# Degree histogram of a graph layer split 128 by 49 instead of 64 by 98, and relations' rows of the last ten superblocks gathered whole

### What does this kernel compute?

```python
x = x + gnn(layernorm(x), [src, dst], edge_type)      # the graph layer
x = x + ffn(layernorm(x))                             # 8 experts, weights by a softmax
# gnn:
m = clifford_linear(h[src] * relation_emb[edge_type], msg_w, msg_b) * gate(relation) 
norm = max(deg_src[src] * deg_dst[dst], 1) ** -0.5    # deg_src: how often a node occurs in src
h_out = clifford_linear(h + segment_sum(m * norm, dst), upd_w, upd_b)
```

### What does the change do?

The node number is split as 128 * high + low: the weights of the histogram's matmul are the 128 low values, the moving operand the 49 high values, and the product is the 128 x 49 tile itself, so the fold goes away. Still 28 blocks are compared at a time. VectorE takes the layer norm statistics of the last 7 of the 49 tiles (`bn_stats`) halfway through the comparisons, and ScalarE those of the other 42. The ring of relations' rows becomes a ring of 45 blocks: superblocks 0 to 185 take three blocks in it, the last ten take four, and for these ten the one-hots, the matmuls of line 747 and the second product on VectorE go away.

```diff
-        oh_lo = [part(HB * LO // 2)... for i in range(2)]          # LO = 64
-        oh_hi = [part(HB * HI // 2)... for i in range(2)]          # HI = 2 * NT = 98
+        oh_lo = [part(HB * P // 2).bitcast(bf16).rearrange("p (c b) -> p c b", b=HB) for i in range(2)]
+        oh_hi = [part((HB * NT + 1) // 2).bitcast(bf16)[:, 0:HB * NT].rearrange("p (c b) -> p c b", b=HB) for i in range(2)]
...
                         for b in range(HB):
-                            last = pe.matmul(ps_bins, oh_lo[h][:, :, b], oh_hi[h][:, :, b],
+                            last = pe.matmul(ps_deg, oh_lo[h][:, :, b], oh_hi[h][:, :, b],
                                              start=False, stop=True, skip_group_check=True)
...
-                pe.wait_ge(deg_bins, 1)
-                pe.matmul(ps_deg, ident[0:LO, :], deg_lo[:, 0:HI:2], start=True, stop=False)
-                pe.matmul(ps_deg, half, deg_lo[:, 1:HI:2], start=False, stop=True).then_inc(deg_mm, 1)
...
-                for t in range(NT):
+                for t in range(XS):                                 # XS = 42
                     link(s_.activation(sq, xall[:, t, 0:D], ACT.Square, bias=mean[:, t:t + 1], ...
...
-                onehots(first, HIT)
-                dve.wait_ge(oh_used, 2 + 2 * HIT)
-                v.tensor_copy(deg_lo, ps_bins).then_inc(deg_bins, 1)
+                onehots(first, (first + HIT) // 2)
+                    for t in range(XN):                             # XN = 7
+                        last = v.bn_stats(xst[:, t, :], xall[:, XS + t, 0:D])
+                    link(last)
+                    for t in range(XN):
+                        last = v.bn_aggr(xmv[:, t, :], xst[:, t, :])
...
+                onehots((first + HIT) // 2, HIT)
...
+def ring(nsb, whole):
+    owner, at, place = [-1] * RB, 0, []                             # RB = 45
+    for j in range(nsb):
+        k = SB if j >= whole else GB                                # 4 or 3 blocks
+        at = 0 if at + k > RB else at
+        place.append((at, k, max(owner[at:at + k])))
+        owner[at:at + k] = [j] * k
+        at += k
+    return place
...
+                def gather_r(J):
+                    gather(rtab, rows(J), gr[J % NR], typ, J, PLACE[J][1])
...
-                    if not isinstance(J, int) or J + 1 < NSB:
+                    if not isinstance(J, int) or J + 1 < WHOLE:
                         rel_pe(J + 1, j + 1)
...
+                    cut = PLACE[J][1] * DX
+                    last = v.tensor_tensor(H[:, J % NH, 0:cut], H[:, J % NH, 0:cut], rows(J), ALU.mult)
+                    if J >= WHOLE:
+                        last.then_inc(prod, 1)
+                        return
```

More of the change, by code:

```diff
@@ L16 @@
 NH = 8
-NR = 15
+RB = 45
 GB = 3
@@ L50, in sizes @@
     assert n < nt * P
+    whole = ends[pairs[-1]] if pairs else nsb
     alike = [g for g in pairs if g + 2 in pairs and ends[g + 1] - ends[g] == step == ends[g + 2] - ends[g + 1]]
     loop = range(alike[0], alike[-1] + 1) if alike else range(0)
-    return nt, nsb, groups, ends, step, loop
+    return nt, nsb, groups, ends, step, loop, whole
+def ring(nsb, whole):
[7 more added lines that the diff above has]
+    return place
 def build(nc, a, out, n, e, nrel):
@@ L58, in build @@
     ALU, ACT, AX = mybir.AluOpType, mybir.ActivationFunctionType, mybir.AxisListType
-    NT, NSB, GROUPS, END, STEP, LOOP = sizes(n, e)
+    NT, NSB, GROUPS, END, STEP, LOOP, WHOLE = sizes(n, e)
+    PLACE = ring(NSB, WHOLE)
+    NR = RB // GB
     NG = len(GROUPS)
@@ L64, in build @@
     RT = nrel // 4
+    XC = 7 if NT % 7 == 0 else 1
+    XN = NT // XC
+    XD = (4 * XN + 6) // 7
+    XS = NT - XN if XC > 1 else NT
     T = 2 * P
     HB = max(h for h in range(1, 29) if NB % (2 * h) == 0)
-    LO, HI = 64, 2 * NT
-    IC = max(LO, HI)
     ds = bass.ds
@@ L72, in build @@
     span = [wide[g] + wide[g + 1] if g + 2 < NG else 512 for g in range(NG)]
-    early_r, early_h = min(NR, NSB), min(NH, NSB)
+    early_r, early_h = min([j for j in range(NSB) if PLACE[j][2] >= 0] + [NSB]), min(NH, NSB)
     burst = min(END[1], NSB - 1) if NG > 1 else 0
-    NTC = -(-NSB // TC)
+    NTC = -(-WHOLE // TC)
     RT_PARTS = ((0, RT // 16 * 16), (RT // 16 * 16, RT))
@@ L95, in build @@
         H = sb("H", [P, NH, SB * DX])
-        R = sb("R", [P, NR, GB * DX])
+        R = sb("R", [P, RB * DX])
         RH = sb("RH", [RT, 4, DX], f32r)
@@ L146, in build @@
         lg = sb("lg", [P, 2, NE])
-        Rflat = R[:, :, :].rearrange("p a b -> p (a b)")
+        Rflat = R[:, :]
         cut = [SB * DX, SB * DX + NB, SB * DX + NB + 2 * SB, SB * DX + NB + 3 * SB, SB * DX + NB + 3 * SB + SB * T]
@@ L160, in part @@
             return hflat[:, at[0] - words:at[0]]
[L162 to L166, removed]
+        oh_lo = [part(HB * P // 2).bitcast(bf16).rearrange("p (c b) -> p c b", b=HB) for i in range(2)]
+        iota_cb = part(HB * P // 2).bitcast(bf16).rearrange("p (c b) -> p c b", b=HB)
+        oh_hi = [part((HB * NT + 1) // 2).bitcast(bf16)[:, 0:HB * NT].rearrange("p (c b) -> p c b", b=HB) for i in range(2)]
+        dst_i = Rflat[:, 4 * D:4 * D + NB].bitcast(i32)
         lo_b = S[:, :, :, :].rearrange("p a b c -> p (a b c)")[:, 0:NB // 2].bitcast(bf16)
@@ L170, in build @@
         hi_i = hflat[:, NB:2 * NB].bitcast(i32)
-        assert 2 * NB <= oh_at + HB * HI // 2
+        assert 2 * NB <= HB * P
         rext = part(4 * DX).rearrange("p (k c) -> p k c", k=4)
@@ L178, in build @@
         ones0 = h2flat[0:1, 3 * D:3 * D + P]
-        half = hgB[0:LO, 0, 0:P]
-        deg_lo = hgB[0:LO, 0, P:P + HI]
         bo4 = carry[0:4 * NE, 1, 0, :]
@@ L190, in build @@
         sq = hgA[:, 0, :]
+        xst = hgB[:, 0, 0:6 * XN].rearrange("p (t c) -> p t c", c=6)
+        xmv = hgB[:, 0, 6 * XN:8 * XN].rearrange("p (t c) -> p t c", c=2)
         gbc = gwb[:, D:D + 1]
@@ L199, in build @@
         Yp = ctx.enter_context(nc.psum_tensor("y", [P, 2, 512], fp32))
-        ps_bins = Yp[0:LO, 0, 0:HI]
-        ps_deg = Yp[:, 0, 256:256 + NT]
+        ps_deg = Yp[:, 0, 0:NT]
         ps_base = Yp[:, 1, 0:NSB]
         ps_flag = Yp[0:1, 1, 256:256 + P]
-        XC = 7 if NT % 7 == 0 else 1
-        XN = NT // XC
-        XD = (4 * XN + 6) // 7
         HIT = NB // (2 * HB)
@@ L218, in build @@
         w2_zero, zeroed, dd_in, row_ready = (sem(x) for x in ("w2_column", "sums_zeroed", "dd_in", "row_ready"))
+        x_stats = sem("x_stats")
         nm_in, nm_ready = sem("nm_in"), sem("nm_ready")
-        deg_bins, deg_mm = sem("deg_bins"), sem("deg_mm")
         tb_ld = [sem(f"types_loaded{i}") for i in range(3)]
@@ L241, in build, with rows, gathered @@
         g_gath = [sem(f"g_gathered{g}") for g in range(NG)]
+        def rows(J):
+            return R[:, PLACE[J][0] * DX:(PLACE[J][0] + PLACE[J][1]) * DX]
+        def gathered(J):
+            return sum(16 * PLACE[j][1] for j in range(J % NR, J + 1, NR))
         class Ring:
@@ L331, in _ @@
                     if g + 3 < NTC:
-                        sp.wait_ge(oh_t, TC * (g + 1))
+                        sp.wait_ge(oh_t, min(TC * (g + 1), WHOLE))
                         load_types(g + 3)
@@ L357, in _ @@
                 pool.memset(ones0, 1.0)
-                pool.memset(half, 0.0)
                 pool.memset(ident[:, :], 0.0).then_inc(pool_own, 1)
@@ L364, in _ @@
                 pool.wait_ge(pool_own, 3)
-                pool.affine_select(out=half, in_=half, compare_op=ALU.not_equal, fill=1.0,
-                                   base=LO, pattern=[[-1, P]], channel_multiplier=1)
                 pool.affine_select(out=ident[:, :], in_=ident[:, :], compare_op=ALU.not_equal, fill=1.0,
@@ L382, in _, with gather, gather_h @@
                 pool.wait_ge(cl_ready, turned_signs)
-                def gather(tab, ring, sems, ix, J, slot, blocks):
+                def gather(tab, to, done, ix, J, blocks):
                     for b in range(blocks):
                         pool.indirect_dma_start(
-                            out=ring[:, slot, b * DX:(b + 1) * DX], out_offset=None, in_=tab,
-                            in_offset=bass.IndirectOffsetOnAxis(ap=ix[:, J * SB + b:J * SB + b + 1], axis=0)).then_inc(sems[slot], 16)
+                            out=to[:, b * DX:(b + 1) * DX], out_offset=None, in_=tab,
+                            in_offset=bass.IndirectOffsetOnAxis(ap=ix[:, J * SB + b:J * SB + b + 1], axis=0)).then_inc(done, 16)
+                def gather_h(J):
+                    gather(htab, H[:, J % NH, :], gh[J % NH], src, J, SB)
+                def gather_r(J):
+                    gather(rtab, rows(J), gr[J % NR], typ, J, PLACE[J][1])
                 pool.wait_ge(tab_r, 48)
@@ L392, in _ @@
                 for J in range(early_r):
-                    gather(rtab, R, gr, typ, J, J, GB)
+                    gather_r(J)
                 pool.wait_ge(dloc_done, 1)
@@ L399, in _ @@
                 for J in range(early_h):
-                    gather(htab, H, gh, src, J, J, SB)
```

(53 more changed lines are left out.)

### What did one profiled run look like?

How to read it: one execution, slowest core, us unless ns; L and a number is a source line. 1 busy time by engine, 2 the same in 40 slices (tenths; PEclk the granted TensorE clock), 3 DMA queues, 4 the chain that set the end, 5 groups by cost and what they waited for, 6 DMA issues and landing times.

```text
span 2030.2 us, 34715 instructions
## 1 busy us (share of the span) xinstructions
PE 1940.5 (96%) x13129; PEld 1766.1 (87%) x13130; DVE 897.1 (44%) x2024; ACT 678.7 (33%) x1384; POOL 1398.8 (69%) x1402
## 2 busy tenths in 40 slices
PE   5993998999999999999999999999999999999998
PEld 5992887888899899889989989988998998898888
DVE  4555544344444444444444444444444444444342
ACT  2802232233323323333333333333233233333445
POOL 3822777777777777777777777777777777777600
PEclk8555898999999999999999999999999999999999
DMA  7216543443444344344344434434434443444300
GB/s 235 82 29 198 184 120 105 122 121 99 125 121 122 106 122 119 104 125 122 104 125 120 120 104 121 121 104 123 122 107 119 123 120 104 121 120 113 88 12 6
DMA packets 96806, 231.47 MB, mean 114 GB/s; under 512 B 24617, under 2 KB 45351, under 8 KB 96729
## 3 DMA queue, kind: packets, MB, share of 16 engines
q0 software_dynamic: 65856, 182.73, 32.8%
q1 hardware_dynamic: 30058, 46.73, 7.2%
q10 hardware_dynamic: 815, 1.16, 0.2%
HBM read 217.08 MB, written 13.44 MB: 114 GB/s over the span
## 4 chain that ended last, share of the span: by engine, by line
PE 84%; POOL 9%; issue 3%; DMA 1%; DVE 1%; ACT 1%; SPq 0%; POOLq 0%; DVEq 0%
PE z L693 31%; PE y L723 16%; PE agg L738 15%; PE pr L747 8%; PE y L618 7%; POOL H L386 6%; PE y L669 3%; POOL R L386 3%; PE y L660 2%; PE z L645 1%; PE y L681 1%; PE y L661 1%; DMA H<-h_table,src 1%; DMA h_table<-big 1%; PE y L715 0%
## 5 line engine op out<-in xcount | busy, mean ns | idle before, releaser
L386 POOL DMA_INDIRECT H<-h_table,src x784 | 785.1, 1001 | 309.3 <-issue 235.4
L386 POOL DMA_INDIRECT R<-r_table,typ x588 | 601.7, 1023 | 202.5 <-issue 202.5
L548 ACT ACTIVATE h<-z,bns 128x256 f32<-128x256 f32 (+1 forms) x864 | 416.7, 539 | 903.1 <-PE z L693 900.7
L1069 DVE SCALAR_TENSOR_TENSOR acc<-y,wg,acc 128x256 f32<-128x256 f32 x392 | 173.4, 480 | 575.2 <-PE y L723 575.1
L738 PE MATMUL agg<-S,H 128*86 128x64 f32 x4704 | 397.9, 243 | 0.0
L738 PEld LDWEIGHTS agg<-S,H 128*86 128x86 f32 x4704 | 393.9, 160 | 0.1
L693 PE MATMUL z<-hT,big 128*128 128x256 f32 (+1 forms) x1728 | 386.3, 368 | 2.2 <-ACT h L548 2.2
L723 PE MATMUL y<-big,h 128*128 128x256 f32 x1568 | 378.2, 382 | 1.7 <-DVE lg L1032 1.6
L693 PE MATMUL z<-h,big 128*128 128x256 f32 (+1 forms) x1728 | 376.6, 361 | 0.4
L693 PEld LDWEIGHTS z<-h,big 128*128 128x128 f32 x1728 | 306.6, 192 | 36.2 <-ACT h L548 1.0
L723 PEld LDWEIGHTS y<-big,h 128*128 128x128 f32 x1568 | 292.0, 190 | 41.5 <-issue 1.9
(11 more groups left out here) (163 smaller groups left out, 990.9 us busy)
## 6 DMA issues: line engine op xcount, KB each, us to landing
H<-h_table,src POOLq DMA_INDIRECT x784, 2.8
tb<-in_typ_row SPq DMA_DIRECT2D x25, 448.0 KB
R<-r_table,typ POOLq DMA_INDIRECT x588, 2.8
h_table<-big SPq DMA_DIRECT2D x7, 910.0 KB, 8.3
big<-in_x SPq DMA_DIRECT2D x7, 896.0 KB, 10.9
big<-in_w SPq DMA_DIRECT2D x8, 768.0 KB, 4.4
acc<-in_x SPq DMA_DIRECT2D x22, 256.0 KB, 3.8
out<-acc SPq DMA_DIRECT2D x22, 256.0 KB
```

Source lines behind the costliest of these rows:

```text
L386: pool.indirect_dma_start(out=ring[:, slot, b * DX:(b + 1) * DX], out_offset=None, in_=tab, in_offset=bass.IndirectOffsetOnAxis(ap=ix[:, J ...
L548: last = s_.activation(o[:, m, 0:wide_], z_[:, m, 0:wide_], ACT.Relu, bias=bns[:, l, 1, c:c + 1], scale=bns[:, l, 0, c:c + 1])
L1069: last = v.scalar_tensor_tensor(out=acc[:, g % 3, t, :], in0=b[:, t * D:(t + 1) * D], scalar=wg[:, t, e_:e_ + 1], in1=acc[:, g % 3, t, :], ...
```

### How long did it take before?

| | |
|---|---|
| median of 3 runs | 2031.54 us (2031.03 to 2038.73) |
| the profiled execution | 2032.06 us, span 2030.2 us |
| busy | TensorE 96%, its weight loads 87%, GpSimd 69%, VectorE 44%, ScalarE 33% |
| chain that ended last, by engine | TensorE 84%, GpSimd 9%, issue 3%, DMA, VectorE and ScalarE 1% each |
| chain, lines of the change | 618 (histogram) 7%, 747 (relations by TensorE) 8% |

### Faster or slower?

The edit saved 2.9% of the run time.

The kernel after takes 1975.21 us (median of 4 runs, 1974.55 to 1975.34) against 2034.13 us (2031.03 to 2038.73) for the kernel before on the same chips: ratio 0.9708, 95% interval 0.9686 to 0.973, faster by 58.9 us. The profiled executions differ by 57.5 us (spans 2030.2 and 1972.7 us).

A forecast was written before the change was run, and what follows sets the result against it. The prediction took TensorE's weight loads and matmuls of the degree histogram, set by operand reading, to bound the kernel where the change acts first; 49 + 1.5 + 9.5 = 60 us saved gave 1971 us, range 1956 to 1996.

The forecast's parts named there:

- the histogram: Degree histogram on TensorE, 784 weight loads and matmuls: claimed to end near 112 us, 49 us earlier.
- the fold that goes away: After the histogram, the fold of two halves is removed: claimed to give 1.5 us.
- the last ten superblocks: At the end, where TensorE sets the time: ten superblocks lose their relation matmuls, 0.95 us each, 9.5 us.
- What bounded the histogram: TensorE's histogram blocks: operand reading, not the clock, sets 172 ns; if 98 moving columns set it, 49 cost about 86.
- The two ways to the other side: Histogram operands: strided weight columns set the interval, about 2155 us, or both operands' columns add up, near 2033 us.
- the strided weight columns set the interval: Rival in TensorE's histogram: 128 weight columns double it, kernel about 2155 us; slower was given 0.07.
- the columns of both operands add up: Rival in TensorE's histogram: 177 against 162 columns, gains only cancel, near 2033 us; same was given 0.06.
- VectorE as the next limit: In the histogram, VectorE's comparisons become the limit: 2.9 us for 28 blocks, 103 ns a block.
- The seven tiles' statistics: Seven tiles' statistics inserted among VectorE's histogram comparisons: claimed to add about 5 us.
- All behind it shifts: After the histogram, TensorE and GpSimd both start earlier, so everything behind shifts; no loss from the 49 us was counted.
- slack for GpSimd's ten more gathers: In the last ten superblocks, GpSimd's ten more gathers, about 1.25 us each, were claimed to find slack.

### Why was the prediction right, and where a step of it missed?

The forecast was 1971 us, from 49 us in the histogram, 1.5 in the fold that goes away, and 9.5 in the last ten superblocks. Measured were 1975.2 us, 58.9 faster (57.5 between the two traces), and the main cause is the histogram: the degrees of the nodes are ready 52.0 us earlier (110.39 us instead of 162.40), and about 47.8 of that reach the body of the kernel (superblocks 39 to 184); the last ten superblocks bring the other 9.7. Of the 52.0, 50.5 are the histogram itself (its last matmul ends at 110.36 us instead of 160.87) and 1.5 the fold.

- **What bounded the histogram.** The forecast said that the reading of the operands sets the 172 ns a block, more likely the 98 moving columns than the 64 weight columns. Right where it was used: with 128 weight columns and 98 moving ones the matmuls start every 174.4 ns, with 49 moving every 92.5, with 25 moving every 64.4. The size was nearly right: at 1.75 ns a column 49 should have taken 86 ns. But the moving columns aren't the whole cause: 64 weight columns with 49 moving ones took 123.5 ns, so half of the moving columns alone would have given 48 of the 79 ns. The remaining 31 came with the change from 64 to 128 weight columns, that is, by all that the runs show, because the load of 128 is quicker than that of 64; the forecast had not counted on this. The Trainium skill (TensorE: Matmul & The Clock Gate, section Weight-path perf modes) states that a fast weight load comes on when the weights are 128 columns and not float32. The runs agree: pairs with 128 bfloat16 weight columns start as often as every 64.4 ns (25 moving columns), those with 64 no more often than every 123.5 (49 moving).
- **The two ways to the other side.** That the strided weight columns set the interval, and 128 of them take twice as long, is refuted by the same runs; that the columns of both operands add up, too (with 98 moving columns, 128 weight columns instead of 64 cost 2.7 ns a block).
- **VectorE as the next limit.** Forecast 103 ns a block; in the trace 56 blocks took 5.78 us, 103.2 ns, of which TensorE worked 5.49. The two are nearly even: with only 25 moving columns, 28 ns a block less for TensorE, the degrees came no more than 3.9 us earlier. The seven tiles' statistics cost 3.3 us (69.80 to 73.13), not 5.
- **All behind it shifts: the step that failed.** It was taken for granted that GpSimd starts as much earlier as the degrees do. The degrees came 52.0 us earlier, the first gather of x 45.6, the body 47.8. VectorE's comparisons now follow each other nearly without a pause, and each holds a gather of GpSimd that starts beside it (0.95 us alone, 2.4 to 2.75 beside a comparison). The 45 early gathers of relations' rows end at 134.4 us instead of 116.6 and run beside the store of the table of x, which takes 27.5 us instead of 21.1. With 15 of them moved behind it, the store took 21.5 us and the first gather of x came 4.7 us earlier, 25.7 us after the degrees, close to the 25.0 of the kernel before; and with the histogram slowed to 123.5 or 174.4 ns a block by other numbers of columns, so that all 45 gathers end before the store, it took 21.1 us again. But GpSimd sets the pace of the next superblocks: with the 15 gathers there the body was only 35.8 us ahead, 12.0 less, and that kernel took 1989.25 us. That the held gathers are why they end so late is read from the trace; no run took the hold away.
- **The last ten superblocks.** Forecast 9.5 us and slack for GpSimd's ten more gathers; measured 9.7, 0.97 for each. With the old way in these ten put back, the distance stays at 43.2 us over all ten; with a histogram of the old length and the new way in these ten it grows from 0.1 to 9.7. GpSimd's last gather ends at 1885 us, 41 us ahead of the last superblock.

Sum: 52.0 - 4.2 + 9.7 = 57.5 us, the difference of the two spans, against a forecast of 60. In part that is luck: the degrees came 1.5 us earlier than forecast, and this covers some of the 4.2 us that were lost behind them.

### What carries over to other kernels?

When the longest operation of a stage halves, look at what used to run in its shadow: here GpSimd's early gathers ended 70.8 us ahead of the first gather of x before the change and 7.4 us ahead of it after, beside the store that this gather waits for; the store took 6.4 us longer, and the body starts 4.2 us less early than the degrees. For a stream of load and matmul pairs, price both operands by themselves, since the quick one changes with the shape: splitting 128 by 49 gains on the moving side and on the weight side at once. Further cuts of this histogram brought nothing that the runs can tell: with the degrees 2.7 us earlier (all statistics on ScalarE) the kernel took 1973.9 us, with 3.9 us (25 moving columns) 1977.45 in its one execution. In both the early gathers ran into the store as well, which took 28.2 and 27.5 us; shorter gathers were not tried.

### What did the runs show of the hardware?

- Pairs of a weight load and a matmul on bfloat16 columns 28 elements apart: with 128 weight columns and 25 moving ones they start every 64.4 ns, so a load of 128 columns takes no more; with 64 weight columns and 49 moving ones every 123.5 ns, which the load of 64 columns would explain.
- Neither rate follows the granted clock: 25 pairs of 64 weight columns by 98 moving ones lie in 4 us at 2.4 GHz and in 4 us at 1.2 GHz, 46 and 45 pairs of 128 by 49.
- An indirect gather that GpSimd issues during a VectorE comparison of two bfloat16 tiles in SBUF is held until 0.8 us after the comparison's end (2.41 and 2.75 us instead of 0.95); one that starts 0.84 us ahead of a comparison still takes 0.95, and beside VectorE's scaling of x, an operation on one tile, a gather takes 0.98. The Trainium skill (SBUF — State Buffer, section Who interferes with whom) says that a VectorE instruction with two inputs in SBUF contends with a GpSimd instruction that reads SBUF; this case's gathers, which read their indices there, agree with that. Where the same section tells of a probe in which `tensor_tensor` did not stall a DMA, the measurement decides for these gathers: they were held.
